# Summing three own rows of a group in TensorE's PSUM instead of VectorE, in one round of a graph network

### What is the reference?

```python
acc = x
for _ in range(N_LAYERS):                 # 3
    x = _lgconv(x, src, dst, norm, n)     # segment_sum(x[src] * norm, dst)
    acc = acc + x
return acc / (N_LAYERS + 1)
...
x = _layernorm(x + _L1_gnn_ref(edge_index, x), axis=-1)
```

### What was edited?

TensorE forms the weighted sum of the three own rows of a group: three products of a 125x125 matrix (the identity times five, the identity, the identity) with the loaded rows of 512 columns accumulate in one PSUM bank, h1 for group A and h2 for group B. VectorE then makes one addition, of this bank and the scaled segment sum, where it made three passes. The loads into the own-row buffers wait for the products' semaphore instead of the variance's. In TensorE's order the products of A stand before the transposes back of A, and those of B before those of B. A new tile holds the identity times five; it is written once, after round 1.

```diff
+        ident5 = length_all[:, 2368:2368 + D]
...
+        own_bank = ("h1", "h2")
...
                         if r == 3:
                             if not isinstance(k, int) or k:
-                                wait(sp, "e_var", 2 * PAIRS + g - 2, sep=True)
+                                wait(sp, "own_ps", g - 2, sep=True)
...
+                def own_rows(b):
+
+                    g = 2 * k + b
+                    if r != 3:
+                        return
+                    if isinstance(k, int) and k == 0 and b == 0:
+                        for i in (1, 2):
+                            wait(pe, f"m{i}_sb", AFTER[2].stop - 1)
+                        pe.wait_ge(s["diag"], 11)
+                    wait(pe, "own_used", g - 2)
+                    wait_dma(pe, got_self[b], 3 * (k + 1), LOAD)
+                    for i, by in enumerate((ident5, ident, ident)):
+                        one = mm(ps[own_bank[b]][0:P, 0:J * D], by[0:P, 0:P], flat(self_in[i][b]), start=i == 0,
+                                 stop=i == 2)
+                    one.then_inc(s["own_ps"], 1)
...
                 if not part.beside:
                     edge_in(A)
                     edge_in(B)
+                    own_rows(A)
                     edge_out(A)
+                    own_rows(B)
                     edge_out(B)
                     return
...
                     if r == 3:
                         wait(act, "e_rows", G)
                         if not isinstance(k, int):
-                            wait(act, "e_var", 2 * PAIRS + g - 2, sep=True)
+                            wait(act, "own_used", g - 2)
                         by_col(e1[b], rows(r_bank(r, b)), "rcnt", g).then_inc(s["e_ps_free"], 1)
...
                     if r == 3:
-                        q = Steps(dve, s["step3"], 2 * J + 3, g)
-                        wait_dma(dve, got_self[b], 3 * (k + 1), LOAD)
-                        q.inc(v.tensor_tensor(e3[b][:, :, :], self_in[1][b][:, :, :], self_in[2][b][:, :, :], ALU.add))
+                        q = Steps(dve, s["step3"], 2 * J, g)
+                        wait(dve, "own_ps", g)
                         wait(dve, "e_ps_free", 2 * PAIRS + g)
-                        q.wait()
-                        q.then(v.tensor_tensor(e1[b][:, :, :], e1[b][:, :, :], e3[b][:, :, :], ALU.add))
-
                         wait(dve, "e_rdy", G - 2)
-                        q.then(v.scalar_tensor_tensor(out=flat(e2[b]), in0=flat(self_in[0][b]), scalar=5.0,
-                                                      in1=flat(e1[b]), op0=ALU.mult, op1=ALU.add))
+                        v.tensor_tensor(e2[b][:, :, :], rows(own_bank[b]), e1[b][:, :, :], ALU.add
+                                        ).then_inc(s["own_used"], 1)
+                        wait(dve, "own_used", g)
                         q.then(stats(q, e2[b], e_st[b], e_mv[b]))
...
+                v.tensor_scalar(ident5[:, :], ident[:, :], 5.0, None, ALU.mult).then_inc(s["diag"], 1)
```

More of the change, by code:

```diff
@@ L246, in gnn_kernel @@
             "u_step z_step z_step2 u_step2 u_var u_std u_scl x_out_rdy loc1_ps loc1_sb loc2_ps loc2_sb v_rdy "
-            "e_T e_self_T e_dT_sb scan self_add e_rows e_mean e_ps_free e_var e_std e_rdy e_shift e_w e_vv "
+            "e_T e_self_T e_dT_sb scan self_add own_ps own_used e_rows e_mean e_ps_free e_var e_std e_rdy e_shift e_w e_vv "
             "step0 step3 step7 step8 root_T root_cut root_put root_in lane_set diag "
@@ L954, in radial @@
                     pe.wait_ge(s["p_found"], 2 * PAIRS)
+                if r == 3:
+                    wait(pe, "own_used", 2 * PAIRS - 1)
                 if r in (1, 2):
```

### What does the profiler show before the change?

How to read it: one execution, slowest core, us unless ns; L and a number is a source line. 1 busy time by engine, 2 the same in 40 slices (tenths; PEclk the granted TensorE clock), 3 DMA queues, 4 the chain that set the end, 5 groups by cost and what they waited for, 6 DMA issues and landing times.

```text
span 3973.7 us, 79465 instructions
## 1 busy us (share of the span) xinstructions
PE 2819.2 (71%) x16452; PEld 2195.4 (55%) x16452; DVE 3043.2 (77%) x10179; ACT 2079.5 (52%) x5343; POOL 2220.7 (56%) x2217
## 2 busy tenths in 40 slices
PE   3777768888888862327999899989999323366665
PEld 3666666666566642225677677667776222245454
DVE  6878785777689867875888688867888788676676
ACT  1111115777689951225777687777777555311111
POOL 4777764444356645652555355534554565477776
PEclk9877778999899975557999999999999655677777
DMA  3455447999787779995555455555555566433332
GB/s 98 139 144 139 135 120 156 238 244 238 191 168 157 153 144 175 186 175 139 169 164 163 137 162 166 165 150 149 163 162 154 141 157 155 120 100 97 99 97 79
DMA packets 708371, 604.85 MB, mean 152 GB/s; under 512 B 90945, under 2 KB 579161, under 8 KB 708206
## 3 DMA queue, kind: packets, MB, share of 16 engines
q1 hardware_dynamic: 637886, 461.46, 39.1%
q0 software_dynamic: 70400, 142.50, 21.2%
HBM read 348.97 MB, written 256.46 MB: 152 GB/s over the span
## 4 chain that ended last, share of the span: by engine, by line
DVE 33%; issue 18%; POOL 11%; PE 11%; ACT 10%; DMA 8%; SPq 6%; DVEq 2%; ACTq 1%; POOLq 0%
DVE run L1616 6%; SPq L303 5%; POOL g_src L643 5%; POOL out_dram L698 4%; DVE u_st L1517 4%; DVE v_sb L1660 4%; DMA loc<-table 3%; DVE v_sb L1657 3%; POOL g_dst L643 2%; DVE z_st L1517 2%; PE ps_e L817 2%; ACT e_out L1053 2%; DMA table<-loc 2%; ACT x_out L1053 2%; DVE u_mv L1520 2%
## 5 line engine op out<-in xcount | busy, mean ns | idle before, releaser
L643 POOL DMA_INDIRECT g_src<-table,index_slot_or_local x1000 | 992.3, 992 | 919.9 <-PE ps_e L720 530.8
L643 POOL DMA_INDIRECT g_src<-table,index_slot_or_zero x600 | 611.0, 1018 | 594.1 <-PE ps_e L720 220.0
L1616 DVE TENSOR_TENSOR_SCAN run<-mask,run,ps_e 128x500 f32<-128x500 f32 (+1 forms) x250 | 313.2, 1253 | 233.1 <-PE ps_e L720 205.1
L1053 ACT ACTIVATE x_out<-v_sb,u_nb,u_rs 125x128 f32<-125x128 f32 x1000 | 413.0, 502 | 0.0
L725 PE MATMUL ps_r<-ident,run 128*125 128x128 f32 x400 | 95.0, 376 | 345.5 <-DVE run L1616 343.6
L867 PE MATMUL ps_h<-x2T,w_gcn 128*128 128x500 f32 x500 | 262.7, 607 | 57.5 <-ACT x2T L1053 56.0
L731 PEld LDWEIGHTS ps_h<-w_gcn,h2T 128*125 128x125 f32 x2000 | 257.8, 190 | 68.3 <-issue 63.5
L725 PEld LDWEIGHTS ps_r<-ident,run 128*125 128x125 f32 x400 | 72.1, 254 | 401.2 <-DVE run L1616 399.2
L720 PE MATMUL ps_e<-ident,g_src 125*128 125x125 f32 x1200 | 217.2, 312 | 106.4 <-DMA g_src<-table,index_slot_or_local 78.1
L876 PE MATMUL ps_h<-h1T,w_gcn 128*128 128x500 f32 x500 | 258.4, 598 | 26.7 <-ACT h1T L1053 26.7
L731 PEld LDWEIGHTS ps_z<-w_sage_self,xT 128*125 128x125 f32 x2000 | 251.0, 188 | 37.2 <-issue 34.5
(11 more groups left out here) (285 smaller groups left out, 7455.5 us busy)
## 6 DMA issues: line engine op xcount, KB each, us to landing
table<-e_out SPq DMA_DIRECT2D x400, 224.0 KB
g_dst<-table SPq DMA_DIRECT2D x300, 224.0 KB
x_in<-in_x_dram SPq DMA_DIRECT2D x200, 224.0 KB
out_dram<-x_out SPq DMA_DIRECT2D x200, 224.0 KB
table<-loc SPq DMA_DIRECT2D x150, 224.0 KB
loc<-table SPq DMA_DIRECT2D x150, 224.0 KB
g_src<-table,index_slot_or_local POOLq DMA_INDIRECT x1000
work<-in_dst_ext_dram SPq DMA_DIRECT2D x50, 250.5 KB
```

Of the source, the lines that this page charges most:

```text
L643: pool.indirect_dma_start(out=dst[:, j, :], out_offset=None, in_=src, in_offset=bass.IndirectOffsetOnAxis(ap=index[:, j:j + 1], axis=0)).t ...
L1053: return nc.scalar.activation(out_, in_, func, bias=bias, scale=scale)
L1616: v.tensor_tensor_scan(run[b][:, :], mask[:, bass.ds(g * C, C)], ps[e_bank(r, b)][:, 0:C], run[1 - b][:, C - 1:C], ALU.mult, ALU.add).then ...
```

### How long did it take before?

| | us |
|---|---|
| median of three runs (lowest to highest) | 3982.08 (3966.83 to 3989.8) |
| the profiled execution: its time | 3975.5 |
| the profiled execution: its span | 3973.7 |
| busy PE (TensorE) | 2819.2 |
| busy DVE (VectorE) | 3043.2 |
| busy ACT (ScalarE) | 2079.5 |
| busy POOL (GpSimd) | 2220.7 |

### What did the forecast say?

Transfers were taken as round 3's limit; earlier loads could use only the DMA's 2 to 5% room, 7 to 17 us, and first additions cost under 1 us. Sum: about 8 us less, 3974 us, range 3940 to 4010 us.

### Did it help?

About level: a run takes 0.39% more time than it did.

The changed kernel takes 3987.44 us (median of 20 runs, 3975.4 to 4002.57), the kernel before 3971.84 us (median of 20 runs, 3960.74 to 3989.8): a ratio of 1.0039, 95% interval 1.0025 to 1.0052. It is 15.6 us slower. The profiled execution of after took 3976.19 us (span 3974.4 us), near the quick end of its runs, so that the traces of the two kernels hardly differ in length and have to be read part by part.

A forecast was written before the change was run, and what follows sets the result against it.

The forecast's parts named there:

- the gain in the sum: Whole kernel: the terms of round 3 together were to make it about 8 us less.
- The round is limited by its transfers: Round 3: DMA engines busy 95 to 98%, five moves of 500 rows per group at some 180 GB/s, set the limit.
- VectorE's relief: Round 3: two VectorE passes less per group, some 70 us in 50 groups, alone giving almost nothing but a shorter tail.
- A shorter tail: Round 3: the only gain expected from removing VectorE's two passes alone; no separate size given.
- Products of 3.6 us at half clock, 1.8 us at full: Round 3, TensorE: three products of 512 columns per group, priced from four transposes taking 1.2 us at half clock.
- the loads would start up to 1.9 us earlier per pair: Round 3: loads released by products, 48 us in all if the DMA had room; it has 7 to 17 us.
- 3.7 us to its variance: Round 3: VectorE's work on a group's landed own rows until their variance column releases the buffers.
- The danger that TensorE's order holds up transposes: Round 3: group B's products delay the next pair's transposes; 1.8 us a pair exposed at half clock would give 4027 us.

### Why was the prediction wrong?

Forecast were 3974 us, 8 us less than the 3982.08 us known then; measured was 0.39% more than before, 15.6 us (interval 0.25 to 0.52%). That 3987.44 us lies between 3940 and 4010 us and within 0.5% is luck and no merit of the working: the gain in the sum didn't come, and what came instead was named only as a danger or not at all.

**The cause has two parts: TensorE's new order of work in round 3, and the moved code behind it. With both undone the loss is gone.** With the transposes back put ahead of the products in TensorE's order, the changed kernel was 0.16% over before; with fulfilled waits that bring the later code back to its old place, 0.29% over; with both, 0.09% under (interval 0.25% under to 0.06% over), the same as before. So the order in round 3 makes 0.22% without the padding (0.38, the mean of 0.39 and 0.37 from two timings of the changed kernel, less 0.16) and 0.38% with it (0.29 and 0.09), on average about 12 us; the place of the code makes 0.09 and 0.25%, on average about 7 us, and in the unchanged kernel a shift of the later code alone cost 0.26%, 10 us. Each such difference is uncertain by about 0.2%, each average by 0.15%, so the two parts are not ranked. The place of the code is seen in the traces too; the part of the order rests on the times alone, and it is assumed that it costs the same on every chip: the two runs with the transposes put ahead were on chips where the kernel before takes 3999 and 4000 us, and the changed kernel itself was not timed there.

**The round is limited by its transfers: it fits, though no run moved fewer bytes.** From 1500 to 1800 us the DMA engines were busy 95 to 98% before and 99 to 103% after the change, at about 180 GB/s in both. VectorE's relief (from 77 to 81 down to 60 us per 100 us) bought nothing: round 3 took 397.0, 401.5 and 399.2 us in three traces with the new sum, 397.2 and 395.8 us in two with the old sum. A shorter tail didn't come either: from the last scan of round 3 to the first gather of round 4 it took 18.5 us instead of 16.8.

**Products of 3.6 us at half clock, 1.8 us at full: too small.** The price was taken from four transposes of as many columns, one instruction each. A product of 512 f32 columns is two instructions; three took 5.14 us at half clock and 2.58 us at full, 4.0 us on average. TensorE's clock rose, from 0.50 to about 0.79, but the products of A stand behind a wait and run mostly at half clock.

**So the loads would start up to 1.9 us earlier per pair, worth 8 us as far as the DMA has room: this step failed.** They start later. From the landing of a group's own rows to the issue of its next loads the median went from 5.3 to 5.4 us for group A and from 4.2 to 5.9 us for group B. The forecast had taken the quicker group B of before, 3.7 us to its variance, for both.

**The danger that TensorE's order holds up transposes: right in kind.** Named were the next pair's forward transposes, 1.8 us a pair, 45 us in all. What counted, by the times, were the transposes back: ScalarE waited 156.5 us of 300 us for them (61.2 before), and 66.2 us with them put ahead, while GpSimd's wait for the forward transposes stayed at 91 us (59.1 before) and the time still came back. This makes the wait of the transposes back the likely path and does not prove it: round 3 took 402.3 and 401.9 us in the two traces with them put ahead, no less than in the three with the changed order, and single traces scatter by about 5 us. Where in the round the 12 us arise stays open.

**The length of the added work was no cost that could be seen.** The same number of products in the old kernel, bound to nothing, changed the time by 0.03% (interval 0.11% less to 0.18% more). With two of the three products left out the changed kernel was slower, 0.63% over before; TensorE ran there at a clock of 0.55 to 0.59 and stood 95 us of 300 us for own rows.

**Missing altogether: rounds that the diff doesn't touch.** Rounds 4 to 8 took 2129 and 2132 us instead of 2121 us, since VectorE's code behind round 3 had moved by 25 instructions. Putting them back gave 2120 us, and 2121 us with the order undone as well; moving the old kernel's code by 231 instructions gave 2131 us. One trace blurs this: the old kernel with the unbound products, its VectorE code unmoved, took 2127 us there. Some 2 us of this lie inside rounds 4, 5 and 7, where in round 4 a gap of 221 instead of 103 ns recurs every two pairs; the rest lies between the rounds, and how it comes about there is not shown. That 231 acts as minus 25 does fits blocks of 256 instructions. The Trainium skill, "Runtime: NRT & Kernel Launch", section "Instruction fetch mechanics", says that code is fetched in blocks of 256 instructions and that crossing a boundary is mostly hidden. The traces are consistent with that block length, though no other shift was run; the place of the code was not hidden here, at 8 to 11 us of the kernel. That these gaps are fetches is inferred and not seen in the trace.

### What carries over to other kernels?

Before a sum moves to an engine that works in order, look at what stands behind it there: an instruction that waits for a transfer holds up everything after it, and by the times here its place in the order mattered (about 12 us) where the length of the added work did not (0.03%). Where the DMA engines are busy all the time, as here at 95% and more, expect nothing from a relieved engine; and measure a new release against the old one for each group before counting on it. And when a difference of some tenths of a per cent is to be explained, cut both traces into stages first: a part in untouched stages can come from the place of the code, here 8 to 11 us, and padding the streams to their old length tells.

### What did the runs show of the hardware?

Fulfilled waits on VectorE, in a stretch where it idles, changed the time of an otherwise equal kernel by 0.26% through the place of the code behind them; 461 of them made 231 instructions of about 0.1 us each, which all fitted into the idle stretch. Less work on TensorE went with a slower kernel: with one product in place of three, round 3 took 416.6 us instead of 397.0 and 401.5 us, and the granted clock in it was 0.55 to 0.59 instead of about 0.79. And a product of 125x125 by 512 f32 columns shows as two instructions of 0.75 to 0.86 us on average, 0.43 us at full clock, where four transposes of 128 columns show as four single ones and took 0.44 us together.
